# A vision tower layer on one core: a rebuilt opening, and an ending with finer interleaving

## The diff under test

- The rows of the first quad come in ten transfers on SyncE's queue in place of three on ScalarE's: six from the scratch (class, fine and mid tokens), and four straight from the large token tile in SBUF, which no longer has to be stored first. Half of each mid tile is stored by SyncE, half by ScalarE, in four transfers a tile in place of two. The value weights are loaded ahead of all this, the fine tiles of the other quads are stored after it.
- TensorE does the first quad's transposes before the last three token tiles and the windowed keys, in place of after them; the bias bands come between the query and key products. ScalarE rounds the first weights before it waits for the large tile. VectorE takes the statistics of the first quad ahead of tile 13 in place of 18, and those of the second quad after the first band in place of after the values.
- GpSimd splits the last group of weights after `xn` of the second quad is written, in place of beside it. `w_o` and `w_out` are loaded later.
- In quad 1 the transposes of slot 0 come ahead of the probabilities; in the last quad a part of `wo` is left for a later slot, and in the tail `down` of a tile is made in three parts of two products, between transposes, projection and values.

```diff
-FIRST_WRITES, FINE_WRITES, COARSE_WRITES = G // 2, (B - G) // 2, 2 * 4 + 2
+FIRST_WRITES, FINE_WRITES, COARSE_WRITES = G // 2, (B - G) // 2, 4 * 4
 REST = TOK_TILES.index(("fine", G // 2))
-FIRST_ROWS = len(TOK_TILES) - 3
-KEYS_AT = len(TOK_TILES) - 3
 FIRST_MID, LARGE = TOK_TILES.index(("mid", 0)), TOK_TILES.index(("large", 0))
+FIRST_ROWS, LATE_TILES = LARGE + 7, len(TOK_TILES) - 3
+FIRST_LOADS = [(max(a, t0), min(b, t0 + rows)) for t0, rows in TILES
+               for a, b in [(i * T, i * T + FIRST_TOKEN[2]) for i in range(G)] if max(a, t0) < min(b, t0 + rows)]
+FIRST_MOVES = [(i * T + FIRST_TOKEN[2], (i + 1) * T) for i in range(G)]
+EXTRA_LOADS = len(FIRST_LOADS) + len(FIRST_MOVES) - len(TILES)
...
 }
-FIRST_WO, FIRST_REST, FIRST_BIAS, LAST_WO = (7, 0), (7, 2), (0, 1), (7, 1)
+FIRST_WO, FIRST_REST, FIRST_BIAS, LAST_WO, LAST_REST = (7, 0), (7, 2), (3, 0), (7, 1), (7, 2)
...
             + [("v", 0, j) for j in range(len(TILES))] + [("xt", 1, 0)])
+BANDS_AT = ("qk", 6)
...
 def planned(q, slot, part):
     plan = PLAN_FIRST if q == 0 else PLAN_LAST if q == NQ - 1 else PLAN
-    items = [("down" if kind == "held" else kind, q + QUAD_OF[kind], n) for kind, n in plan.get((slot, part), ())
+    entries = plan.get((slot, part), ())
+    if q == 1 and slot == 0:
+        entries = [entry for p in range(2) for entry in plan[0, p]] if part == 0 else []
+    items = [("down" if kind == "held" else kind, q + QUAD_OF[kind], n) for kind, n in entries
...
         items.append(("wo_rest", q, 0))
+    if q == NQ - 1 and (slot, part) == LAST_REST:
+        items.append(("wo_rest", q, 0))
...
 def probs_ahead(q, slot):
-    return slot % 2 == 0 and not edge(q) and slot != GELU_AT[q] + 1
+    if edge(q):
+        return (q, slot) == (NQ - 1, 2)
+    return slot % 2 == 0 and slot != GELU_AT[q] + 1
 def rel_image(q, slot):
...
         first_wr = sem("first_wr")
+        large_wr = sem("large_wr")
...
+        def rows_landed(q):
+
+            return (q // 2 + 1) * 16 * len(TILES) + (1 - q % 2) * 16 * EXTRA_LOADS
+
+        def store_mid(eng, i, Y):
+
+            t = TOK_TILES[i][1]
+            rows = h_dram[:, FIRST_TOKEN[1]:FIRST_TOKEN[2], :].rearrange(
+                "b (Y y X x) d -> y x Y X b d", Y=2, X=2, y=2)[t // 2, t % 2, Y]
+            for X in range(2):
+                eng.dma_start(rows[X], tok_sb[2 * Y + X::4, i, :]).then_inc(coarse_wr, 16)
...
         def evacuated(eng, kind, q, n, part=0):
...
+            load_weights("v", WV, WIN)
+            for i in range(FIRST_MID, LARGE):
+                sp.wait_ge(tok_add, i + 1)
+                store_mid(sp, i, 1)
+            sp.wait_ge(first_wr, FIRST_WRITES * 16)
+            sp.wait_ge(coarse_wr, COARSE_WRITES * 16)
+            sp.wait_ge(cls_wr, 16)
+            sp.wait_ge(cleared, 1)
+            for a, b in FIRST_LOADS:
+                j, row = divmod(a, TILE)
+                sp.dma_start(h_in[row:row + b - a, 0, j, :], h_rows[a:b, :]).then_inc(h_ld[0], 16)
+            sp.wait_ge(tok_add, LARGE + 1)
+            for img, (a, b) in enumerate(FIRST_MOVES):
+                j, row = divmod(a, TILE)
+                n = b - a
+                sp.dma_start(h_in[row:row + n, 0, j, :], tok_sb[img * n:img * n + n, LARGE, :]).then_inc(h_ld[0], 16)
...
                 sp.dma_start(rows, tok_sb[:, i, :]).then_inc(fine_wr, 16)
-            sp.wait_ge(h_ld[0], 16 * len(TILES))
-            load_weights("v", WV, WIN)
+            sp.wait_ge(fine_wr, FINE_WRITES * 16)
+            sp.wait_ge(large_wr, 16)
+            load_quad(1, 1)
             load_weights("in", WIN, WCOLS)
-            sp.wait_ge(fine_wr, FINE_WRITES * 16)
-            sp.wait_ge(coarse_wr, COARSE_WRITES * 16)
-            sp.wait_ge(cls_wr, 16)
-            sp.wait_ge(cleared, 1)
-            load_quad(1, 1)
             sp.dma_start(b_in[:, :], ins["b_in"]).then_inc(ld["bin"], 16)
-            sp.dma_start(w_o[:, :, :].rearrange("p c d -> p (c d)"), ins["w_o"]).then_inc(ld["o"], 16)
-            sp.dma_start(w_out[:, :, :].rearrange("p m d -> p (m d)"), ins["w_out"]).then_inc(ld["out"], 16)
...
             load_band(0, 1)
+            sp.dma_start(w_o[:, :, :].rearrange("p c d -> p (c d)"), ins["w_o"]).then_inc(ld["o"], 16)
...
                 if q == 0:
+                    sp.dma_start(w_out[:, :, :].rearrange("p m d -> p (m d)"), ins["w_out"]).then_inc(ld["out"], 16)
...
             def bias(q, par, _):
-                pool.wait_ge(h_ld[par], (q - par) * 24 + 48)
+                pool.wait_ge(h_ld[par], rows_landed(q))
...
             work["norm1"](1, 1, 0)
+            pool.wait_ge(ln1_step, 18)
...
             pool.wait_ge(ld["const"], 32)
-            pool.wait_ge(ln1_step, 18)
...
             keep_streaming(2)
-            for i, (kind, t) in enumerate(TOK_TILES):
-                if i == KEYS_AT:
-                    windowed_keys()
+            def token_tile(i):
+
+                kind, t = TOK_TILES[i]
+                bank = tok_ps[i % len(tok_ps) if i < LATE_TILES else 3 + i - LATE_TILES]
...
                     products = [(pix[:, s, c, :], w_tok2[:, s, c, :]) for s in range(SUB) for c in range(PC)]
-                wait(pe, tok_add, i - len(tok_ps) + 1)
+                wait(pe, tok_add, i - len(tok_ps) + 1 if i < LATE_TILES else i - 2)
...
                         pe.wait_ge(ld[f"w2{n // PC}"], 16)
-                    last = nc.tensor.matmul(tok_ps[i % len(tok_ps)][:, 0:D], lhs, rhs, start=(n == 0),
-                                            stop=(n == len(products) - 1))
+                    last = nc.tensor.matmul(bank[:, 0:D], lhs, rhs, start=(n == 0), stop=(n == len(products) - 1))
...
+
+            for i in range(LATE_TILES):
+                token_tile(i)
             def take(kind, q, n, part=0):
...
                 pe.wait_ge(ot_evac, q * G + images)
-                chunks = FIRST_CHUNKS if q == 0 and j == 0 else OC
+                chunks = FIRST_CHUNKS if q in (0, NQ - 1) and j == 0 else OC
...
+
+            def down_part(q, j, a, b):
+
+                t0, rows = TILES[j]
+                bank, full = take("down", q, j) if a == 0 else (work_ps[BANK_OF[("down", q, j, 0)][0]], None)
+                for m in range(a, b):
+                    last = nc.tensor.matmul(bank[0:rows, 0:D], hid[:, m, t0:t0 + rows], w_out[:, m, :],
+                                            start=(m == 0), stop=(m == MH - 1))
+                if b == MH:
+                    last.then_inc(work_full[BANK_OF[("down", q, j, 0)][0]], 1)
             def down(q, par, j):
...
             def tail(q, par):
...
                 probs_transpose(lagged(q, par, 0, LAG_PROBS))
-                for kind, quad, n in TAIL[:1]:
+                down_part(q - 2, 1, 0, 2)
+                wo(q - 1, 1 - par, 1)
+                probs_transpose(lagged(q, par, 1, LAG_PROBS))
+                down_part(q - 2, 1, 2, 4)
+                weighted_values(lagged(q, par, 2, LAG_VALUES))
+                down_part(q - 2, 1, 4, MH)
+                for kind, quad, n in TAIL[2:]:
                     work[kind](quad, quad % 2, n)
-                probs_transpose(lagged(q, par, 1, LAG_PROBS))
-                weighted_values(lagged(q, par, 2, LAG_VALUES))
-                for kind, quad, n in TAIL[1:]:
-                    work[kind](quad, quad % 2, n)
-
-            pe.wait_ge(p_done, 2)
-            bias_bands()
...
             pe.wait_ge(ld["const"], 32)
-            pe.wait_ge(tok_add, len(TOK_TILES))
+            pe.wait_ge(tok_add, LATE_TILES - 4)
             xt(0, 0, 0)
+            for i in range(LATE_TILES, len(TOK_TILES)):
+                token_tile(i)
+            windowed_keys()
             pe.wait_ge(w_split, 2)
+            pe.wait_ge(tok_add, LATE_TILES + 1)
             for kind, q, n in PROLOGUE:
+                if (kind, n) == BANDS_AT:
+                    pe.wait_ge(p_done, 2)
+                    bias_bands()
+                if (kind, n) == ("rel", 0):
+                    pe.wait_ge(tok_add, len(TOK_TILES))
...
                     break
+                if i == LARGE:
+                    round_weights(0)
...
                     continue
-                if kind == "mid":
-                    rows = rows.rearrange("b (Y y X x) d -> y x Y b X d", Y=2, X=2, y=2)[t // 2, t % 2]
-                else:
-                    rows = rows.rearrange("b (Y X) d -> Y b X d", Y=2)
-                for Y in range(2):
-                    act.dma_start(rows[Y], tok_sb[64 * Y:64 * Y + 64, i, :]).then_inc(coarse_wr, 16)
-
-            round_weights(0)
-            act.wait_ge(coarse_wr, COARSE_WRITES * 16)
-            act.wait_ge(first_wr, FIRST_WRITES * 16)
-            act.wait_ge(cls_wr, 16)
-            act.wait_ge(cleared, 1)
-            for j, (t0, rows) in enumerate(TILES):
-                act.dma_start(h_in[0:rows, 0, j, :], h_rows[t0:t0 + rows, :]).then_inc(h_ld[0], 16)
+                if kind == "large":
+                    act.dma_start(rows, tok_sb[:, i, :]).then_inc(large_wr, 16)
```

(30 more changed lines are left out.)

## The computation

```python
h = tok_ref(x, W0, b0, W1, b1, W2, b2)            # patches @ W + b for p = 8, 16, 32
h = concat([cls_tok, h], axis=1)                  # [32, 85, 192]
xn = layernorm(h)
q = heads(xn @ Wq) * K ** -0.5; k = heads(xn @ Wk); v = heads(xn @ Wv)
content = einsum('bhtk,bhsk->bhts', q + r_w_bias, k)
rel = relative_shift(einsum('bhtk,rhk->bhtr', q + r_r_bias, pos_emb @ Wrk))
h = h + einsum('bhts,bhsv->bhtv', softmax(content + rel), v) @ Wo + bo
h = h + gelu(layernorm(h) @ in_weight.T + in_bias) @ out_weight.T
```

## Baseline

| What | Value |
| --- | --- |
| Time, median of 3 | 410.03 us (408.8 to 415.31) |
| Profiled execution, its own time | 410.87 us |
| Profiled execution, span | 408.7 us |
| TensorE matmuls busy | 389.1 us (95%) |
| VectorE / ScalarE / GpSimd busy | 260.6 / 176.9 / 91.8 us |
| Chain that ended last | TensorE 70%, VectorE 8%, issue 7% |

### Its profile

How to read it: one execution, slowest core, us unless ns; L and a number is a source line. 1 busy time by engine, 2 the same in 40 slices (tenths; PEclk the granted TensorE clock), 3 DMA queues, 4 the chain that set the end, 5 groups by cost and what they waited for, 6 DMA issues and landing times.

```text
span 408.7 us, 15481 instructions
## 1 busy us (share of the span) xinstructions
PE 389.1 (95%) x6558; PEld 357.1 (87%) x6558; DVE 260.6 (64%) x678; ACT 176.9 (43%) x356; POOL 91.8 (22%) x125
## 2 busy tenths in 40 slices
PE   8998979989999999999999998999999998899897
PEld 5996969979989999999899998999989997798787
DVE  1135577996748674977569574767587666774521
ACT  0032636533663348234643365244833474337431
POOL 3023442240312022312222031202231222131200
PEclk9999989999999999999999999999999999999999
DMA  8966865552443153423343144314442234320000
GB/s 299 386 177 211 264 149 135 141 129 57 119 113 90 26 127 90 102 59 99 79 114 84 36 118 104 99 25 115 103 97 64 57 98 112 71 64 11 12 17 26
DMA packets 43700, 43.72 MB, mean 107 GB/s; under 512 B 27040, under 2 KB 35568, under 8 KB 43536
## 3 DMA queue, kind: packets, MB, share of 16 engines
q1 hardware_dynamic: 41312, 39.30, 36.9%
q10 hardware_dynamic: 2288, 3.41, 2.4%
q0 software_dynamic: 32, 0.02, 0.0%
HBM read 20.11 MB, written 14.27 MB: 84 GB/s over the span
## 4 chain that ended last, share of the span: by engine, by line
PE 70%; DVE 8%; issue 7%; ACT 1%; POOL 1%; POOLq 0%; DVEq 0%
PE work_ps L792 11%; PE work_ps L905 10%; PE work_ps L956 10%; PE work_ps L941 8%; PE work_ps L806 7%; PE ot_ps L890 6%; PE work_ps L818 6%; PE s_ps L859 5%; PE pt_ps L872 4%; DVE xn L1191 1%; PE work_ps L777 1%; DVE smax L1246 1%; DVE arena_r L1225 1%; PE work_ps L926 1%; DVE shifted L1248 1%
## 5 line engine op out<-in xcount | busy, mean ns | idle before, releaser
L676 POOL TENSOR_TENSOR arena_p<-arena_p,precip 85x340 f32<-85x340 f32 x64 | 48.0, 750 | 219.7 <-DVE precip L1259 219.7
L1257 DVE TENSOR_REDUCE psums<-arena_p 85x4 f32<-85x340 f32 x64 | 31.5, 491 | 43.1 <-ACT arena_p L1038 42.9
L1038 ACT ACTIVATE arena_p<-shifted 85x340 f32<-85x340 f32 x64 | 30.4, 485 | 57.5 <-DVE shifted L1248 57.4
L905 PE MATMUL work_ps<-w_o,arena_o 128*114 128x192 f32 (+1 forms) x284 | 50.7, 328 | 1.3 <-ACT arena_o L1056 1.3
L956 PE MATMUL work_ps<-w_out,hid 128*114 128x192 f32 (+1 forms) x288 | 51.2, 329 | 0.1
L1225 DVE TENSOR_TENSOR arena_r<-work_ps,rel_bias 85x464 f32<-85x464 f32 x64 | 37.7, 629 | 18.7 <-PE work_ps L818 18.7
L1047 ACT COPY arena_p<-pt_ps 85x340 f32<-85x340 f32 x64 | 27.9, 436 | 45.0 <-PE pt_ps L872 44.7
L956 PEld LDWEIGHTS work_ps<-w_out,hid 128*114 128x114 f32 (+1 forms) x288 | 45.9, 178 | 1.4 <-issue 1.1
L905 PEld LDWEIGHTS work_ps<-w_o,arena_o 128*114 128x114 f32 (+1 forms) x284 | 45.4, 178 | 1.8 <-issue 1.6
L890 PE MATMUL ot_ps<-arena_p,arena_v 85*32 85x85 f32 x1536 | 35.4, 238 | 2.3 <-issue 1.2
L890 PEld LDWEIGHTS ot_ps<-arena_p,arena_v 85*32 85x32 f32 x1536 | 28.9, 109 | 9.1 <-issue 5.5
(11 more groups left out here) (123 smaller groups left out, 751.4 us busy)
## 6 DMA issues: line engine op xcount, KB each, us to landing
r_scratch<-arena_r SPq DMA_DIRECT2D x64, 116.0 KB
arena_r<-r_scratch SPq DMA_DIRECT2D x32, 212.5 KB
arena_v<-v_tiles SPq DMA_DIRECT2D x16, 240.0 KB
arena_v<-v_tiles SPq DMA_DIRECT2D x16, 144.0 KB
r_scratch<-arena_r SPq DMA_DIRECT2D x32, 58.0 KB
out_h<-y_sb SPq DMA_DIRECT2D x16, 85.5 KB
h_scratch<-arena_p SPq DMA_DIRECT2D x14, 96.0 KB, 2.1
h_in<-h_scratch SPq DMA_DIRECT2D x14, 85.5 KB
```

What stands on the lines that cost most here:

```text
L676: nc.gpsimd.tensor_tensor(probn[:, buf], prob[:, buf], precip[:, buf].unsqueeze(2).to_broadcast([T, HH, T]), ALU.mult).then_inc(probn_done, 1)
L905: last = nc.tensor.matmul(bank[0:rows, 0:D], ot_sb[:, c, t0:t0 + rows], w_o[:, c, :], start=(c == 0), stop=(c == OC - 1))
```

## Forecast, written ahead of the run

The prediction took TensorE to bound the kernel, busy 389.1 of 408.7 us. Gains of 3.7, 0.5 and 1.5 us summed to 5.7 us, from 410.0 to 404.3 us, with a range of 400.5 to 410.5 us.

## On the chip

Slower: a run takes 2.7% more time than it did.

The changed kernel took 421.22 us (median of 4, 420.78 to 422.77) against 411.02 us for the kernel before on the same chip (median of 4, 408.8 to 415.31); the ratio is 1.0273 with a 95% interval of 1.0212 to 1.0334. It is slower, outside the range and above the time of the rival in the prediction.

A forecast was written before the change was run, and what follows sets the result against it.

The forecast's parts named there:

- the rival in the prediction: Opening: the first quad's rows come at 37 us, the other gains do not cover it, and the kernel takes 412 us.
- the second quad's norm: Second quad's normalization: the split waits until xn is written and statistics come earlier; 3.7 us won.
- the opening: Before the first quad's transposes and first projection products: earlier rows cut TensorE's waits; some 2 us available, 0.5 us counted.
- the tail: At the end: second-layer parts fill three TensorE gaps of about 0.5 us before values and projection; 1.5 us won.
- The way to the other side: Opening: rows at 37 us, TensorE idle from 31.5 to 41, projections over 6 us later; kernel takes 412 us.

## Looking back

### Why the prediction was wrong

The main cause of the outcome is that the first quad's rows came 4.58 us later and that 3.5 us of work, the last three token tiles and the windowed keys, had been put behind the transposes that need those rows. TensorE idled 10.05 us, ran on at half clock, and began the first projection product at 49.47 us in place of 38.29. The rows were late because the value weights (768 KB), loaded ahead of SyncE's half of the middle stores, let the row transfers start 2.64 us later, and because ten transfers took 4.60 us to issue in place of 1.42 us for three; 1.24 us came back by quicker landing. With TensorE's order of before put back, and the rows as late as ever, the kernel took 415.45 us in place of 421.22; with the value weights alone put back behind the row transfers it took 416.7 us; with both, 413.48 us, against 410.05 us for the kernel before beside the first two and 411.02 us beside the third.

The forecast was 404.3 us, by gains of 3.7 us at the second quad's norm (GpSimd's split of weights kept off VectorE's writes of xn), 0.5 us in the opening and 1.5 us in the tail. Point by point:

- The opening, 0.5 us won: this is the step that failed. It was a middle value between rows some 3 us sooner and rows some 3 us later, and everything needed for the second was at hand: value weights ahead of half of the middle stores on a queue that still delivered at 28 us, and ten issues in a row. The first had little to rest on: the rows were said to need fewer stores, but 16 stores of 24 KB took the place of ten of 48 KB, and even with the weights put back behind the row transfers these began at 29.11 us, against 29.12 us in the kernel before. Measured: the last middle store landed at 31.7 us, the ten issues took 4.60 us where three had taken 1.42, and the statistics of the first quad's norm began at 38.16 us in place of 33.58. 11.18 us were lost by the first product: 4.58 us by the rows and 6.60 us between the transposes and the product, which is the 3.5 us of moved work and some 3.1 us more because it ran at half clock.
- The way to the other side, rows at 37 us and 412 us in all: the right mechanism, mis-sized. Rows came at 38.16 us, TensorE idled from 31.7 to 41.76 us, about as said, but the projections started 11.2 us later and not "over 6". The half clock was left out: beside the 3.1 us, 17 projection products ran at 0.284 us apiece in place of 0.155, another 2.2 us (they reached full clock at 54.3 us). Left out too was that the bias bands, 0.9 us of work, moved out of the wait for the rows and behind 30 projection products. When the queries and keys were done TensorE was 13.94 us behind; 3.48 us of it came back at the second quad's norm and 1.03 us in the tail, and the profiled execution ended 10.3 us later (spans of 419.0 and 408.7 us).
- The second quad's norm, 3.7 us: the mechanism and, in that stretch, the size were right. In the changed kernel the three writes of xn took 0.96 us and the idle time of 2.37 us before the transposes was gone; from the first product of values to the second quad's first projection product TensorE needed 3.48 us less. A new wait of 1.23 us in the scores behind it took part of this back. With the split's wait alone moved in the kernel before, that stretch was 3.8 us shorter, but the four times, 405.62 to 416.91 us, against a median of 410.05 us are too scattered to show a gain of the kernel. Why GpSimd's split slows xn: in the trace of before two split instructions of 1.84 and 1.81 us lie at 50.94 to 54.54 us, and of the three writes of xn, from 51.00 to 54.95 us, two took 1.85 and 1.89 us and the last 0.37 us, so that the writes end just behind the second split. The Trainium skill, SBUF — State Buffer, section "SBUF: two separate sides", says that VectorE and GpSimd share one port pair, and that of a GpSimd instruction and a VectorE instruction of certain kinds the one that starts first holds it for its whole length while the other is blocked. The trace agrees, with one long write of xn for each split.
- The tail, 1.5 us: mis-sized. The traces of the changed kernel and of the kernel before with the new ending alone both show 1.0 us less from the last quad's first second-layer tile to the last transposes. The waits of 0.5 us went, but 0.23 us is left at the projection and the tile in parts took 2.59 us of records (0.84, 0.84 and 0.91) where the whole took 2.21. In time the new ending alone made no measurable difference: 409.4 against 410.05 us by the medians, ratio 1.0013 (0.9965 to 1.006).

Why the stores were late: with the value weights ahead of them SyncE issued its eight middle stores from 15.04 to 24.25 us, and the last landed at 31.70 us; with the weights behind the row transfers it issued them from 11.40 to 19.16 us, and the row transfers could be issued 2.65 us sooner (29.11 against 31.76 us). A store was no slower for the weights once issued: the median from issue to landing was 8.2 us with them ahead and 11.5 us with them behind. The Trainium skill, DMA: Bandwidth & Descriptors, section "Queues, rings and completion order", says that on each DMA engine the descriptors of an issuer's ring are consumed in the order of the ring. The two traces agree as far as they go: SyncE's last middle store landed 2.6 us later with the weights ahead of it in its queue, while ScalarE's stores of the same size, in the other queue, took a median of 11.4 and 11.8 us. They don't separate waiting in the ring from the later issue.

What stays open: with order and weights put back the kernel still took 0.6% more than before, although xn and the tail are better in it. Its trace accounts for the opening: rows 2.4 us later than before, the bias bands (0.9 us) behind projection products, and 0.8 us of slower products after a stop that was still 5.06 us long, 4.47 us in all when the queries and keys were done, of which the second quad's norm gave 3.5 us back. The bands were put back in no run. Issuing the four small moves on ScalarE's queue brought the rows 1.35 us forward and the time nowhere (413.13 us): the first weighted values then waited 1.76 us for moves of the value tiles, and the clock fell to 0.91 in the stretch of 60 to 80 us. Whether quicker value moves would let these gains through wasn't tried.

### What to carry to other kernels

Work that needs nothing belongs ahead of the wait, not behind it: putting it behind pays only if the awaited data are sure to come sooner, and if they come late it can cost twice, as idle time and, as here, again as work at the lower clock. Before transfers are split and moved to another queue, add up their issue times and what already stands in that queue. And when an opening is shortened, look at the next wait in line, here the moves of the values: it can take back what the first one gave.

### What the runs showed that was not expected

- How long TensorE stays at half clock (1.2 in place of 2.4 GHz) after such a stop varied. In the changed kernel it idled from 31.7 to 41.76 us and was then granted 0.50 to 54.3 us, over 12 us of nearly unbroken work. With the value weights put back behind the row transfers it idled 8.87 us and resumed the same sequence at 39.87 us, and the clock was full from about 43.3 us. Why the first took so much longer isn't settled.
- A transfer of 3 KB from SBUF to SBUF took SyncE 0.65 us to issue (four in 2.62 us), twice that of a row transfer from the scratch (six in 1.94 us).
- GpSimd's split slows other work of VectorE too: the product of the biases took 0.29 us as a rule, and 1.80 and 1.12 us in two executions in which it began beside the split, and TensorE then waited 2.31 and 1.04 us for the next tile.
